# Softmax sums taken one iteration later, in one pause with the rest scores

## What was changed

`sum_probs` of iteration it-2 moves to the pause ahead of tile 2 of iteration it, into the bank beside the rest scores, and `weigh_rest` of iteration it-1 follows it there, ahead of the rest scores. The pause ahead of tile 5 is gone. Two exceptions catch up at the end: iteration 30 takes also the sums of 29, ahead of its tile 12, and iteration 31 takes those of 30 ahead of its tile 5. In iteration 31 `weigh_rest` is the last product. The finished product counts as complete (`pv_done`) after `weigh_rest` and no longer after tile 24. The copies of the sums get a second buffer (`recip[it % 2]`). In the iterations that reload keys and values, the result is stored behind six pieces, and is that of two iterations before.

```
+        catch_up = {NIT - 2: CATCH_UP_TILES[0], NIT - 1: CATCH_UP_TILES[1]}      # (12, 5)
+        def summed_in(it):
+            return ([it - 2] if 2 <= it < NIT - 1 else []) + ([it - 1] if it in catch_up else [])
         def fills_before(it, t):
-            return it * (STEPS + 1) + place(t) + (t >= SUM_TILE)
+            return it * STEPS + (it == NIT - 1) + place(t) + (it in catch_up and t >= catch_up[it])
         def sum_bank(it):
...
+            return rest_bank(it + 2) + 1
...
                     if reload:                                     # SP
-                        for n in range(K_PIECES - 1):
+                        for n in range(RESULT_AFTER):              # 6
                             keys(j + 1, it, n, shifted)
                             values(j + 1, it, n)
-                    if it > 0:
-                        result(it - 1)
+                    for late, n in enumerate(summed_in(it)):
+                        if late:
+                            sp.wait_ge(o_stored, n * STORES)
+                        result(n)
+                    if reload:
+                        for n in range(RESULT_AFTER, K_PIECES - 1):
+                            keys(j + 1, it, n, shifted)
+                            values(j + 1, it, n)
...
                         if t == REST_TILE:                         # ACT
+                            if it - 2 in summed_in(it):
+                                copy_sums(it - 2)
                             if it > 0:
                                 fetch(it - 1)
                             rest(it)
-                        if t == SUM_TILE and it > 0:
-                            copy_sums(it - 1)
                             if it in WO_ITS:
...
+                        if t == catch_up.get(it):
+                            copy_sums(it - 1)
...
-                    if t in (REST_TILE, SUM_TILE):                 # PE, scores
+                    if t in (REST_TILE, catch_up.get(it)):
                         pe.wait_ge(exp_done, it * STEPS + place(t - 1) + 1)
...
                         if t == REST_TILE:                         # PE, ahead
+                            if it - 2 in summed_in(it):
+                                pe.wait_ge(exp_done, it * STEPS + place(t - 2) + 1)
+                                sum_probs(it - 2)
+                            if it > 0:
+                                weigh_rest(it - 1)
                             rest_scores(it, shifted)
-                        if t == SUM_TILE and it > 0:
+                        if t == catch_up.get(it):
                             pe.wait_ge(exp_done, it * STEPS + place(t - 2) + 1)
                             sum_probs(it - 1)
                         scores(it, t, shifted)
...
                         ahead(it, t + AHEAD_TILES, shifted)
-                        if t == REST_AT:
-                            weigh_rest(it)
                         weigh(it, t)
+                    if it == NIT - 1:
+                        weigh_rest(it)
```

More of the change, by code:

```diff
@@ L53 @@
 FIRST_BANK, SETS, ATTENDED_BANK = 7, (0, 3), 6
-REST_TILE, SUM_TILE = 2, 5
+REST_TILE, CATCH_UP_TILES = 2, (12, 5)
 PILED = (4, 9, 14, 19)
-REST_V_AT, REST_AT = 13, 21
-INVERT_AT, NORMALISE_AT = 7, 12
-REST_AFTER = 5
+REST_V_AT = 13
+INVERT_AT, NORMALISE_AT, LATE_INVERT_AT, LATE_NORMALISE_AT = 7, 12, 14, 18
+REST_AFTER, RESULT_AFTER = 5, 6
 FILL_FROM, FILL_ITS = 9, 8
@@ L711, in last_results @@
 def last_results(sb, sem, dram, shared_rows, o_d, o_stored):
-    recip, o_sb = shared_rows[:, 0, :], [shared_rows[:, 1 + b, :] for b in range(2)]
+    recip, o_sb = [shared_rows[:, 3 * b, :] for b in range(2)], [shared_rows[:, 1 + b, :] for b in range(2)]
     spread = sb("spread", [P, CH // DH], F32)
@@ L782, in spread_sums @@
     pool.wait_ge(a["sums_copied"], it + 1)
-    pool.dma_start(a["sum_d"], a["recip"][0:P:DH, :]).then_inc(a["bounced"], 16)
+    pool.dma_start(a["sum_d"], a["recip"][it % 2][0:P:DH, :]).then_inc(a["bounced"], 16)
     pool.wait_ge(a["bounced"], it * 32 + 16)
@@ L792, in broadcast_inverses @@
     for h in range(HG):
-        pool.dma_start(a["recip"][h * DH:(h + 1) * DH, :], a["inv_d"][h:h + 1, :].to_broadcast([DH, CH])).then_inc(a["inv_in"], 16)
+        pool.dma_start(a["recip"][it % 2][h * DH:(h + 1) * DH, :], a["inv_d"][h:h + 1, :].to_broadcast([DH, CH])).then_inc(a["inv_in"], 16)
 def invert_sums(dve, a, it):
@@ L804, in normalise @@
     o = a["o_sb"][it % 2]
-    dve.tensor_tensor(o, o, a["recip"], ALU.mult).then_inc(a["o_final"], 1)
+    dve.tensor_tensor(o, o, a["recip"][it % 2], ALU.mult).then_inc(a["o_final"], 1)
 def attention(nc, mem, sb0, sem, psum, unbounded, g):
@@ L896, in place @@
             return t + (t >= REST_TILE)
+        catch_up = {NIT - 2: CATCH_UP_TILES[0], NIT - 1: CATCH_UP_TILES[1]}
+        assert REST_TILE < min(CATCH_UP_TILES)
+        def summed_in(it):
+            return ([it - 2] if 2 <= it < NIT - 1 else []) + ([it - 1] if it in catch_up else [])
         def fills_before(it, t):
-            return it * (STEPS + 1) + place(t) + (t >= SUM_TILE)
+            return it * STEPS + (it == NIT - 1) + place(t) + (it in catch_up and t >= catch_up[it])
         def bank(it, t, h):
@@ L910, in sum_bank @@
         def sum_bank(it):
-            return SETS[(fills_before(it + 1, SUM_TILE) - 1) % 2] if it + 1 < NIT else LAST_SUM_BANK
+            if it == NIT - 1:
+                return LAST_SUM_BANK
+            if it + 1 in catch_up:
+                return SETS[(fills_before(it + 1, catch_up[it + 1]) - 1) % 2]
+            return rest_bank(it + 2) + 1
         def rests_piled(it):
@@ L957, in split_rest @@
                     if it > 0:
-                        pool.wait_ge(pv_done, (it - 1) * NT + REST_AT + 1)
+                        pool.wait_ge(pv_done, it * NT)
                     pool.tensor_copy(rest_split[:], rest_probs[:]).then_inc(rest_high, 1)
@@ L982, in _ @@
                 for it in range(NIT):
+                    finishing = summed_in(it)
                     split_rest(it)
                     pile_first(it)
-                    if it > 0:
-                        spread_sums(pool, results, it - 1)
+                    for n in finishing[:1]:
+                        spread_sums(pool, results, n)
                     pile_up(it, 1)
-                    if it > 0:
-                        broadcast_inverses(pool, results, it - 1)
+                    for n in finishing[:1]:
+                        broadcast_inverses(pool, results, n)
                     pile_up(it, 2)
+                    for n in finishing[1:]:
+                        spread_sums(pool, results, n)
                     pile_up(it, 3)
+                    for n in finishing[1:]:
+                        broadcast_inverses(pool, results, n)
                     if it in BIAS_ITS:
@@ L1036, in step @@
                     if reload:
-                        for n in range(K_PIECES - 1):
+                        for n in range(RESULT_AFTER):
                             keys(j + 1, it, n, shifted)
                             values(j + 1, it, n)
-                    if it > 0:
-                        result(it - 1)
+                    for late, n in enumerate(summed_in(it)):
[6 more added lines that the diff above has]
+                            values(j + 1, it, n)
                     if WO_ITS[0] - 1 <= it < WO_ITS[-1]:
@@ L1134, in copy_sums @@
                     act.wait_ge(sums_ready, it + 1)
-                    if it > 0:
-                        act.wait_ge(o_final, it)
-                    act.activation(recip, psum[:, sum_bank(it), :], ACT.Copy).then_inc(sums_copied, 1)
+                    if it > 1:
+                        act.wait_ge(o_final, it - 1)
+                    act.activation(recip[it % 2], psum[:, sum_bank(it), :], ACT.Copy).then_inc(sums_copied, 1)
                 def rest(it):
@@ L1255, in step @@
                         add(it, k)
[L1256 to L1260, removed]
+                        for late, n in enumerate(summed_in(it)):
+                            if k == (LATE_INVERT_AT if late else INVERT_AT):
+                                invert_sums(dve, results, n)
+                            if k == (LATE_NORMALISE_AT if late else NORMALISE_AT):
+                                normalise(dve, results, n)
                         if k == WO_LOW_AT and it in WO_ITS:
@@ L1326, in weigh_rest @@
                         pe.wait_ge(rest_v_stage, 2)
-                    nc.tensor.matmul(psum[:, O_BANK, :], rest_v[:, it // NC, :], rest_split[:], start=False, stop=False)
+                    nc.tensor.matmul(psum[:, O_BANK, :], rest_v[:, it // NC, :], rest_split[:], start=False, stop=True).then_inc(pv_done, 1)
                 def over_keys(bank, lhs, rhs, start, stop):
@@ L1347, in weigh @@
                     p = p_slot(it, t)
-                    over_keys(O_BANK, lambda h: v_st[:, t, h * DH:(h + 1) * DH], lambda h: probs[:, p, h, :], t == 0,
```

(8 more changed lines are left out.)

## The computation

```
q, k, v = (layernorm(x) @ Wq + bq), (ctx @ Wk + bk), (ctx @ Wv + bv)     # 16 heads of 32
A   = softmax(q k^T / sqrt(32))                                         # 4096 queries, 3202 keys
out = (A v) @ Wo + bo ;  x = x + out
```

## The kernel as it stood

| | us |
|---|---|
| median of three runs | 2333.98 (2332.82 to 2336.57) |
| the profiled execution's own time | 2331.29 |
| span of its instructions | 2329.5 |
| PE, DVE, ACT, POOL busy in the span | 2257.5, 2026.0, 1841.8, 746.2 |
| exponentials, L1175 and L1174 | 1159.2 and 478.0 |
| weighing, L1332 | 852.1 |
| scores, L1282 | 779.1 |
| DVE adds, L1240 into even and odd sums | 654.4 and 584.3 |

### Its profile

The page is one execution under the profiler, slowest core; times in us unless marked ns, Lnnn a source line. Parts: engine busy times, 40 slices in busy tenths (PEclk is TensorE's granted clock), DMA queues, the critical chain, the costliest instruction groups (busy, mean ns, idle before and its releaser), DMA issues. The chain is left out here.

```text
span 2329.5 us, 49256 instructions
## 1 busy us (share of the span) xinstructions
PE 2257.5 (97%) x19592; PEld 1084.2 (47%) x19592; DVE 2026.0 (87%) x1831; ACT 1841.8 (79%) x2125; POOL 746.2 (32%) x826
## 2 busy tenths in 40 slices
PE   8999899999999999999999999999999999789999
PEld 7878633333333333333333333333333357578777
DVE  4358589999999999999999999999999989866565
ACT  3213399999999999999999999999999976534333
POOL 2212223232232332232233332322323323245655
PEclk9999899999999999999999999999999999889999
DMA  7436564445564555557566774656654468634464
GB/s 264 163 137 216 187 163 111 108 106 121 126 176 110 121 126 130 136 135 209 129 147 151 159 142 121 172 129 150 149 121 104 99 179 283 212 105 138 144 203 142
DMA packets 149435, 350.75 MB, mean 151 GB/s; under 512 B 33078, under 2 KB 65814, under 8 KB 131932
## 3 DMA queue, kind: packets, MB, share of 16 engines
q0 software_dynamic: 51328, 202.69, 36.7%
q1 hardware_dynamic: 95548, 137.33, 18.3%
q10 hardware_dynamic: 2336, 7.60, 1.1%
HBM read 147.68 MB, written 99.56 MB: 106 GB/s over the span
## 5 line engine op out<-in xcount | busy, mean ns | idle before, releaser
L1175 ACT ACTIVATE probs<-psum 128x1536 f32<-128x1536 f32 x800 | 1159.2, 1449 | 0.0
L1332 PE MATMUL psum<-probs,v_st 128*32 128x512 f32 x6400 | 852.1, 605 | 0.2 <-ACT probs L1175 0.2
L1282 PE MATMUL psum<-q_st,k_st 32*128 32x512 f32 x9600 | 779.1, 425 | 20.8 <-ACT probs L1175 13.1
L1282 PEld LDWEIGHTS psum<-q_st,k_st 32*128 32x128 f32 x9600 | 397.6, 183 | 713.3 <-ACT probs L1174 376.1
L1240 DVE TENSOR_TENSOR even_sums<-even_sums,probs 128x2048 f32<-128x2048 f32 x287 | 654.4, 2280 | 34.6 <-ACT probs L1175 31.7
L1240 DVE TENSOR_TENSOR odd_sums<-odd_sums,probs 128x2048 f32<-128x2048 f32 x256 | 584.3, 2283 | 0.1
L1174 ACT ACTIVATE probs<-psum 128x512 f32<-128x512 f32 x800 | 478.0, 597 | 38.1 <-PE psum L1282 33.9
L1332 PEld LDWEIGHTS psum<-probs,v_st 128*32 128x32 f32 x6400 | 126.0, 108 | 290.5 <-issue 281.4
L2129 PE MATMUL psum<-we_hi,wo 128*128 x624 | 219.6, 413 | 7.9 <-DVE wo L2020 6.1
L980 POOL DMA_DIRECT2D pile<-probs x96 | 88.5, 922 | 249.6 <-DMA pile<-probs 167.8
L959 POOL CAST rest_split<-rest_probs 72x512 fp32r<-72x512 f32 x32 | 38.1, 1192 | 379.8 <-ACT rest_probs L1145 379.8
(11 more groups left out here) (226 smaller groups left out, 2376.3 us busy)
## 6 DMA issues: line engine op xcount, KB each, us to landing
pile<-probs POOLq DMA_DIRECT2D x128, 1024.0 KB, 7.5
token_rows<-rows SPq DMA_DIRECT2D x8, 1028.0 KB, 6.8
xn<-in_x SPq DMA_DIRECT2D x16, 512.0 KB, 6.5
q_st<-qh_scratch SPq DMA_DIRECT2D x32, 256.0 KB, 4.9
q_st<-ql_scratch SPq DMA_DIRECT2D x32, 256.0 KB, 5.6
token_rows<-in_x SPq DMA_DIRECT2D x8, 1024.0 KB, 10.8
biased_rows<-in_bo POOLq DMA_DIRECT2D x8, 1024.0 KB, 21.0
xb<-biased_rows SPq DMA_DIRECT2D x32, 256.0 KB, 4.3
```

Source lines behind the costliest of these rows:

```text
L1175: act.activation(probs[:, p, 1:HG, :], psum[:, bank(it, t, 1):bank(it, t, 1) + HG - 1, :], ACT.Exp, bias=-WIDEST, scale=SCALE).then_inc(ex ...
L1282: return nc.tensor.matmul(psum[:, bank(it, t, h), :], k_st[rows, part, t * P:(t + 1) * P], q_st[it % 2][rows, of, :], start=start, stop=stop)
L1332: mm = nc.tensor.matmul(psum[h * DH:(h + 1) * DH, bank, :], lhs(h), rhs(h), start=start, stop=stop)
```

## On the chip

New time over old: 0.991, so faster.

The changed kernel takes 2313.6 us, the median of four runs (2313.06 to 2315.05), against 2334.8 for four runs of the kernel before beside them (2332.82 to 2336.57): a ratio of 0.991, with a 95% interval of 0.9898 to 0.9921. The profiled execution took 2313.82 us, its span is 2312.0. So the kernel is faster by 21.2 us between medians and by 17.5 between the profiled executions. On PE, the start of the first scores of the attention to the start of the last took 1603.20 us and takes 1585.63: all of the profiled gain, 17.57, lies there. What follows the attention takes 440.7 and 440.6.

The account below looks back on a forecast made before the run. PE working through its fixed order was taken as the bound. 20.1 us saved less 0.5 and 3.4 of charges gives 16.2: from 2331.29 to 2315.1, plus 2.69 to the median, 2317.8, range 2308 to 2328.

Parts of the forecast that it names:

- The merged pause: PE ahead of tile 2: 2.03 us beyond the tiles against 2.66 before, saving 0.63 an iteration, between 0.36 and 0.84.
- ACT's floor: Each old pause costs at least 1.12 us, set by PE's wait for ACT's exponential; that wait was forecast to go.
- What is late next: ACT's chain of `copy_sums`, `fetch` and rest exponential in the pause: both covers hold, by 0.25 and 0.79 us.
- Wo's copies: 0.60 us copies on ACT move into the pause in four iterations; charged 0.5 us in all, between 0 and 1.4.
- DVE: Needs 49.06 us of the new iteration's 49.51, so it fits with 0.45 to spare.
- The rival in which it becomes the bound: DVE keeps the iteration at 50.14 us and only the first and last iterations gain 2.5: 2331.4, chance 0.07.
- The ring and the pile: ACT's waits for piles at reloads and POOL's chain from tile 4 reach PE: charged 3.4 us, between 0 and 5.8.
- a chain that the spread sums make late: POOL's chain from tile 4's exponential, four times when DVE waits for spread sums: charged 4 x 0.75 us.
- The rival in which the ring takes more: Stores beside the reloads stretch a pile by 1.9 us, 5.6 in three reloads: 2325.8 us, chance 0.17.
- The stores: Results land before `fetch`, costed at nothing; rival: at 15 us landing, late in every iteration, 36 us, 2370, chance 0.04.
- The ends: Iterations 0 and 1 save 1.54 and 1.49 us, iteration 30 loses 0.49, iteration 31 breaks even.
- From the profile to the median: 2.69 us added to the profiled forecast of 2315.1, as the median lay above the profiled execution: 2317.8.

Follow-up runs that it names:

- `weigh_rest` alone: Kernel before with only `weigh_rest` of the iteration before moved ahead of the rest scores, both pauses kept: 2320.28 us, ratio 0.9945.
- the second: Profile of the changed kernel measured again without any edit; its runs have a median of 2314.15 us, ratio 0.9909.
- the later catch-up: Changed kernel with the sums of iteration 30 taken ahead of tile 7 of iteration 31 instead of tile 5: 2314.00 us, ratio 0.9911.
- ten slots: Changed kernel with a ring of ten slots for the exponentials instead of nine: 2312.37 us, ratio 0.9900; with sums at tile 7 too, 2313.73.

## Looking back

### Why the prediction was right, and which terms were not

The mechanism and the time hold: 2317.8 was forecast with a range of 2308 to 2328, and it is 2313.6. By its steps:

- **The merged pause** was forecast at 2.03 beyond the tiles and is 1.99. Its four distances were 0.88, 0.98, 0.32 and 0.85, and are 0.89, 0.97, 0.33 and 0.80. The middle between two bounds came out right for `weigh_rest` to the rest scores; no row had shown it, so this was luck. By the Trainium skill's rule (TensorEngine Tiling (Array Packing), Key Properties), read as no drain between two works over the full rows, it would have been 0.22. The trace has 0.33, halfway between that and the 0.42 of a handover to a weighing. Whether this speaks against the rule stays open: within the rest scores of the kernel before, too, the second matmul starts 0.29 behind the first (1042.79 to 1043.08), and the third 0.23 behind the second (1043.08 to 1043.31), so the 0.22 is too low for a matmul that comes first in its shape, as `weigh_rest` does.
- **That ACT's floor goes** is shown by the idle times, gone in the changed kernel, and by the run with `weigh_rest` alone, where one more matmul in the pause costs nothing.
- **What is late next** held: `fetch` at 2.49 (2.4 to 2.6 forecast), and the rest exponential ends in time. Wo's copies cost nothing, where 0.5 was charged.
- **DVE** keeps one wait of 0.5 us an iteration (0.45 forecast). The rival in which it becomes the bound fell by that. Its merge with the pile waits more than before, 6.2 us in five iterations where it was 1.2 in three; no wait of PE follows from that.
- **The ring and the pile** were charged 3.4 us, and cost 1.1 in this profile and 1.4 to 1.5 in the second, by the tiles that got longer. The stall of 0.44 did reach PE, as argued, grew to 0.87, and made its tile 0.68 longer. What was not there is the other part, 4 x 0.75 for a chain that the spread sums make late: DVE's waits for them fell from 3.6 to 2.4, and ACT waits for a pile at only one place more, in iteration 17. The rival in which the ring takes more fell with it.
- **The stores** land, in this profile, 3.4 to 10.9 us ahead of the `fetch` that needs them. The rival had the right place, though: behind eight pieces they are late, three times.
- **The ends.** Iterations 1 and 30 came out as worked out. Iteration 31 was forecast to break even; it lost 0.9 in this execution and nothing in the second (48.48 before, 49.36 and 48.26 after), since the wait for DVE's merge varies, and the forecast had no such wait. Iteration 0 was forecast to gain 1.54 and lost 0.95. The reason is not in its order; PE at that place in the changed kernel, which answers to the earlier trace rows:

```profile
293.52 1.94 PE L1356 MATMUL psum<-probs,v_st 128*32 128x512 f32 x8
295.38 1.65 PE L1306 MATMUL psum<-q_st,k_st 32*128 32x512 f32 x12
296.96 1.36 PE L1356 MATMUL psum<-probs,v_st 128*32 128x512 f32 x8
298.25 0.97 PE L1306 MATMUL psum<-q_st,k_st 32*128 32x512 f32 x12
```

The weighing of 1.94 and the scores of 1.65 are at the 1.2 GHz level, and only at 298.25 the scores have their 0.97. Windows of the changed kernel, and then of the one before, give the granted clock (third number from the end):

```profile
293.50:295.30 1.80, 1.80 (x12) 0.20 (x8) 0.00 (x0) 1.67 (x2) 0.87 (x1) 0.50 0.81 248
...
298.30:300.00 1.70, 1.70 (x24) 0.61 (x20) 0.94 (x1) 1.46 (x3) 0.00 (x0) 1.00 0.84 264
```

```profile
289.90:291.50 1.60, 1.46 (x3) 0.56 (x3) 0.00 (x0) 1.60 (x2) 0.00 (x0) 0.50 0.30 69
291.60:293.00 1.40, 1.29 (x16) 0.65 (x20) 0.00 (x0) 0.87 (x3) 0.66 (x2) 1.00 0.88 281
```

Before, the full clock is there from 291.6 on, 6.0 us behind the first scores; that the clock is granted in full throughout the attention, as is said ahead of the prediction, holds from there on only. When it comes differs from execution to execution: the seven profiles that share this order of iteration 0 (all but before and the two runs that have half of the change, the sums or `weigh_rest` alone) have it between 49.97 and 52.50 us long. One of them can stand beside before: with `weigh_rest` ahead of the sums, the first scores start at 286.41, and the clock is there 5.6 us later.

```profile
290.40:291.90 1.50, 1.50 (x7) 0.55 (x3) 0.00 (x0) 1.35 (x2) 0.00 (x0) 0.50 0.82 255
292.00:293.40 1.40, 0.86 (x12) 0.49 (x12) 0.00 (x0) 0.96 (x2) 0.38 (x1) 1.00 0.79 214
```

There iteration 0 takes 49.97, 1.58 less than before, where 1.54 was forecast. So the term came out about right at a nearly equal clock, and the later clock of the first profile hid it. A single profile can't show a gain of 1.5 there.

- **From the profile to the median.** I added the 2.69 by which the median of before lay above its profiled execution. That offset belonged to one execution, not to the kernel: here the profiled 2313.82 lies 0.2 above the median. Against the profiled execution of before, 16.2 was forecast and 17.5 came. The 4.2 us between forecast and result are that offset, 2.7 + 0.2, and the 1.3 of the sum.

In short, the sum was right by its largest term, and smaller terms were off with opposite signs, so that it came as close as 16.2 to 17.5 in part by luck: iteration 0 and 31 gave 3.4 less, stalls and Wo 2.8 less of a loss, and the pause 1.1 more (28 x 0.04). Of the 1.3 by which the profiled gain exceeds the sum some 0.7 are left; the shorter tiles of every second iteration are a gain that the sum did not have.

### What to carry to other kernels

Where three engines look 97 to 99% busy, read the starts on the engine with the fixed order: what two starts have beyond the usual distance is the price of a place, and an idle time ahead of its last instruction says that another engine sets it as a floor. Put work under a floor that stands, and merge floors where you can, but don't add the two gains: one matmul moved under a floor gave 0.41 us an iteration, two floors merged gave 0.53, and both together 0.67, because the merged pause had no idle time left to cover the matmul. When work of several shapes shares a place, order it so that equal shapes stand together (0.14 us for each change of shape here), and when a result is taken an iteration later, move its store up in the queue that carries it.

### What the runs showed of the hardware that was not expected

- A wait of PE can cost nearly twice its length, and its length alone doesn't tell whether it will. In the kernel that stores behind eight pieces, 0.85 us of idling up to 689.92 us left the next weighing at 1.07 us, while 1.86 up to 1087.72 was followed by a granted clock of 0.50 to 0.55 and a weighing of 1.84. In the changed kernel 1.43 us of idling in iteration 31 was followed by 1.07. Ahead of the same sums of iteration 31, 2.12 us of idling in the kernel that stores behind eight pieces was followed by 1.88 (at 1842.11, granted clock 0.53), and 2.10 in the kernel with `weigh_rest` ahead of the sums by 1.06, at the full clock:

```profile
1841.90 1.06 PE L1356 MATMUL psum<-even_sums,ones 128*32 128x512 f32 x8 [2.10 <-DVE even_sums L1272]
```

  What made the difference stays open.
- Iterations of the changed kernel alternate between 49.34 and 49.47 us, by tiles of 1.894 and 1.900, in both of its profiles and in those with the later catch-up or ten slots. With `weigh_rest` back at tile 21 they don't (49.60 to 49.63 but for the stalls). Nothing here tells why; it stays open, as does what would set the pace if PE's order were shorter still: ACT has 0.32 us an iteration to spare and DVE some 0.5, and that was not tried.
